# Two loads of x issued ahead of 24 small loads of weights at the start of a kernel of convolutions and attention

**Profile.** The page is one execution under the profiler, slowest core; times in us unless marked ns, Lnnn a source line. Parts: engine busy times, 40 slices in busy tenths (PEclk is TensorE's granted clock), DMA queues, the critical chain, the costliest instruction groups (busy, mean ns, idle before and its releaser), DMA issues.

```text
span 4000.2 us, 56479 instructions
## 1 busy us (share of the span) xinstructions
PE 3726.0 (93%) x21202; PEld 3089.2 (77%) x21202; DVE 3030.3 (76%) x2829; ACT 1624.1 (41%) x2912; POOL 210.4 (5%) x376
## 2 busy tenths in 40 slices
PE   4659999999999999999999999999999999999998
PEld 2347788968799687977889687996879778896977
DVE  7987978789777898679787897788986797853020
ACT  3412662237522564126622375225641266212430
POOL 1001000100001000010001000010000000010000
PEclk8879999999999999999999999999999999999999
DMA  4354222823156221732228221562217322260002
GB/s 111 99 148 106 64 63 43 216 63 76 35 120 171 55 67 39 175 99 64 63 44 214 63 76 37 120 169 57 66 39 177 96 65 63 46 166 27 1 7 30
DMA packets 164716, 344.11 MB, mean 86 GB/s; under 512 B 110336, under 2 KB 110576, under 8 KB 164432
## 3 DMA queue, kind: packets, MB, share of 16 engines
q1 hardware_dynamic: 141392, 255.36, 25.9%
q0 software_dynamic: 23040, 84.95, 9.6%
HBM read 189.27 MB, written 150.99 MB: 85 GB/s over the span
## 4 chain that ended last, share of the span: by engine, by line
PE 81%; DVE 10%; issue 5%; ACT 3%; DMA 1%; POOL 0%; SPq 0%; DVEq 0%; ACTq 0%; POOLq 0%
PE banks L936 15%; PE banks L937 15%; PE banks L942 15%; PE banks L951 7%; PE banks L974 6%; PE banks L1003 6%; PE banks L961 6%; DVE feat L702 5%; PE banks L1013 3%; PE banks L967 3%; PE banks L968 3%; DVE e_lo L725 2%; PE banks L990 1%; DMA feat<-feats_d 1%; ACT z L529 1%
## 5 line engine op out<-in xcount | busy, mean ns | idle before, releaser
L702 DVE SCALAR_TENSOR_TENSOR feat<-xin,w,feat 96x1536 f32<-96x1536 f32 x540 | 943.5, 1809 | 1.1
L936 PE MATMUL banks<-e_hi,a_hi 96*96 96x384 f32 x1728 | 597.6, 346 | 40.9 <-ACT a_hi L572 40.9
L936 PE MATMUL banks<-e_hi,wp_hi 96*96 96x384 f32 x1728 | 587.8, 341 | 22.5 <-DVE e_lo L828 11.5
L937 PE MATMUL banks<-e_lo,a_hi 96*96 96x384 f32 x1728 | 595.2, 345 | 0.0
L937 PE MATMUL banks<-e_lo,wp_hi 96*96 96x384 f32 x1728 | 586.8, 340 | 0.0
L702 DVE SCALAR_TENSOR_TENSOR feat<-xin,wh,feat 96x1536 f32<-96x1536 f32 x288 | 520.8, 1808 | 53.5 <-ACT feat L488 52.7
L702 DVE SCALAR_TENSOR_TENSOR feat<-xin,wv,feat 96x1536 f32<-96x1536 f32 x288 | 521.0, 1809 | 8.9 <-ACT feat L488 8.9
L500 ACT ACTIVATE sqjunk<-feat 96x1536 bf16<-96x1536 f32 x192 | 284.3, 1481 | 231.9 <-DVE feat L702 228.4
L563 ACT ACTIVATE res<-banks 96x768 f32<-96x768 f32 x96 | 77.6, 808 | 728.2 <-PE banks L942 728.2
L936 PEld LDWEIGHTS banks<-e_hi,a_hi 96*96 96x96 f32 x1728 | 287.0, 166 | 74.1 <-issue 35.0
L961 PEld LDWEIGHTS banks<-mats,z 96*96 96x96 f32 x3072 | 294.7, 168 | 60.6 <-issue 46.8
(11 more groups left out here) (145 smaller groups left out, 4844.9 us busy)
## 6 DMA issues: line engine op xcount, KB each, us to landing
feats_d<-feat SPq DMA_DIRECT2D x160, 576.0 KB, 4.1
feat<-feats_d SPq DMA_DIRECT2D x160, 576.0 KB, 6.7
feat<-in_x SPq DMA_DIRECT2D x48, 576.0 KB, 6.9
res<-in_x POOLq DMA_DIRECT2D x96, 288.0 KB, 4.0
out<-x POOLq DMA_DIRECT2D x96, 288.0 KB, 2.8
out<-res POOLq DMA_DIRECT2D x96, 288.0 KB, 4.4
xin<-in_x SPq DMA_DIRECT2D x32, 792.0 KB, 8.7
xin<-in_x SPq DMA_DIRECT2D x16, 684.0 KB, 10.3
```

What stands on the lines that cost most here:

```text
L702: dve.scalar_tensor_tensor(out=dst, in0=src, scalar=taps_w[d](k), in1=dst, op0=ALU.mult, op1=ALU.add).then_inc(tap_done, 1)
L936: pe.matmul(dst, whi[:, t, :], rows(e_hi, a0, n, dx), start=(t == CENTRE_FIRST[0]), stop=False)
L937: pe.matmul(dst, whi[:, t, :], rows(e_lo, a0, n, dx), start=False, stop=False)
```

**Starting point.**

- time, median of 3 runs: 3996.01 us (3994.72 to 4003.68)
- span of the profiled execution: 4000.2 us
- PE busy: 3726.0 us (93%)
- DVE busy: 3030.3 us (76%)
- ACT busy: 1624.1 us (41%)
- first image, VectorE idle before the third chunk's statistics: 9.86 us

**Reference program.**

```python
x = x + _L0_conv_ref(_gn(x), ...)   # four directional 7-tap convolutions, weighted by an attention, then a 3x3 convolution
x = x + _L1_conv_ref(_gn(x), ...)   # attention over channels with a Fourier branch, then a projection

def _gn(v, G=32, eps=1e-05):
    g = v.reshape(B_, G, C_ // G, H_, W_)
    m = jnp.mean(g, axis=(2, 3, 4), keepdims=True)
    s = jnp.var(g, axis=(2, 3, 4), keepdims=True)
    return ((g - m) / jnp.sqrt(s + eps)).reshape(v.shape)
```

**Change tried.** For the first image the 24 loads are issued behind the fourth chunk of x, not behind the second. Nothing else is touched.

```diff
                     sp.dma_start(feat[:, s], x[:, n * CR * W:(n + 1) * CR * W]).then_inc(feat_loaded[s], 16)
-                    if first_image(b) and n == 1:
+                    if first_image(b) and n == DIRS - 1:
                         for dst, src in loads:
                             sp.dma_start(dst, src).then_inc(w_loaded, 16)
```

**Outcome.** The kernel needs nearly the same time, 0.16% less.

| | before | after |
|---|---|---|
| time, median of 21 runs each, same chip | 3999.15 us (3991.97 to 4007.44) | 3994.54 us (3987.64 to 3997.88) |
| ratio, 95% interval | | 0.9984 [0.9978, 0.9991] |
| span of the profiled execution | 4000.2 us | 3988.6 us |
| start of the sixth chunk's statistics | 26.71 us | 23.39 us |

The kernel became 4.6 us faster by the medians, 0.12%; by the interval of the ratio 3.6 to 8.8 us. The 11.6 us between the two spans are not the change's worth: single executions of one kernel lie up to 15.5 us apart.

The account below looks back on a forecast made before the run. It took the first image's chain behind the sixth chunk of x as the bound; DMA idle time of 0.66 + 1.62 + 0.54 = 2.8 us, saved from 3996, gave 3993.2 us, range 3987.5 to 3998.5.

Parts of the forecast that it names:

- The loads hold x back by their issuing: Sync queue, first 33 us: 24 loads, some 11 us of issuing, hold the third chunk of x back to 13.21 us.
- The way to be slower that the prediction named: Small loads issue for 11 us from 13 us on; sixth chunk's statistics near 29 us, time 3998; slower had chance 0.04.
- The bytes are the same, so the gain is the DMA idle time, 2.8 us: DMA engines, 8 to 14 us: only the order differs; 2.8 us idle gets filled, sixth chunk arrives 2.8 us earlier.
- The weights come at about 18 us, in time for users that need them by about 26 us: First image's weights: landing later, perhaps at 18 us, costs nothing, as users need them by about 26 us.
- Time saved at the last chunk reaches the end whole: From the sixth chunk's statistics one chain runs through normalisation and taps, so the -2.8 us should reach the end.
- The spread of the runs is larger than the effect: Whole kernel time: the 2.8 us, 0.07% of 3996, is less than the 9 us spread of the runs before.

**Why the prediction was right, and where its argument was not.**

The prediction was 3993.2 us (3987.5 to 3998.5), 2.8 us less than the 3996.0 us then known for the kernel before, within 0.2%; measured were 3994.54 us, 4.6 us less than the 3999.15 us of the kernel before in the same session, with an interval of 3.6 to 8.8 us, and in a second session 2.5 us less (ratio 0.9995 [0.9986, 1.0003]).

**The main cause.** The first image's statistics need all six chunks of x, and two more of them now go ahead of the loads. In the records of the packets the sixth chunk's transfer starts at 19.11 us instead of 21.93, 2.8 us sooner: two transfers, 4.7 us together, no longer stand behind the loads, and x starts again behind them at 16.29 us instead of 14.43, 1.9 us later. The sixth chunk's statistics start at 23.39 and 23.63 us in two traces of the kernel after, and at 26.71 and 26.46 us in two of the kernel before: about 3.1 us sooner. (Two more runs of the new order, with 3.6 and 34.8 us of waiting put in behind this point, had 23.54 and 24.27 us.) What the medians of the first session show beyond these 3 us has no cause shown, and the second session does not repeat it.

- *The loads hold x back by their issuing.* Right. SyncE takes about 0.47 us for each of the 24, and in the kernel before, with the next chunk of x waiting behind them until 13.21 us, the DMA engines were busy for 0.67, 0.19 and 0.73 of the time from 8 to 14 us. The Trainium skill, page "DMA: Bandwidth & Descriptors", section "Issuing engines are not separate DMA queues", says that the sequencer's time to initiate a DMA is usually small relative to the DMA itself. For these loads the trace disagrees: at a share of 0.19 from 10 to 12 us, with one issue straight behind the other, the issuing was the limit. The way to be slower that the prediction named, loads that hold up x for 11 us more behind the chunks, did not come: with two chunks moved ahead x's first packet came 1.62 us behind its issue at 14.67 us.
- *The bytes are the same, so the gain is the DMA idle time, 2.8 us.* This step failed as an argument; that its number fitted was luck. With only one chunk moved ahead the share from 2 to 14 us rose from 0.79 to 0.96, 2.0 us less idle, and yet the sixth chunk's transfer started 1.39 us sooner and its statistics 0.84 us. With the loads put behind the first chunk instead the share fell to 0.61, 2.2 us more idle, and the transfer started 1.42 us later, the statistics 0.50 us. In a second trace of the kernel before the same sum of idle time from 8 to 14 us gives 3.3 us, not 2.8. In single traces of the four orders each chunk moved is worth 1.4 us at the start of that transfer (1.42, 1.39 and 1.43 us for the second, third and fourth chunk), and two make 2.8. A busy share is not an amount of work: the DMA engines of the kernel after moved 270 GB/s at a share of 1.04 from 8 to 10 us and 204 GB/s at 1.30 from 12 to 14. The bytes moved from 2 to 22 us, 4.08 MB before, 4.42 with one chunk moved ahead and 4.72 with two, come near the gain: 0.64 MB at 245 GB/s, the rate of the kernel before from 14 to 22 us, are 2.6 us.
- *The weights come at about 18 us, in time for users that need them by about 26 us.* Right: 18.55 us, when TensorE's wait for the last of them ended, and the first user on the chain, VectorE's `wp_lo`, began at 25.19 us.
- *Time saved at the last chunk reaches the end whole.* Right. With 34.8 us of waiting put in at that place in the kernel after, the normalisation started 35.8 us later (the sixth chunk itself came 0.9 us later in that run), the first image's last taps also came 35.8 us later, and the median of four runs was 35.3 us higher. With 3.6 us put in, which sets the start back to that of the kernel before and 0.6 us beyond it, the gain was gone: the kernel took 3.8 us more than the kernel before (ratio 1.0013 [1.0004, 1.0021]). The 3 us beyond those 0.6 are not explained, so a smaller worth of the new order beyond its earlier start is not shut out.
- *The spread of the runs is larger than the effect.* Right, and it can account for a part of the difference between 4.6 and 2.8 us. The first two traces differed by 11.6 us: 3.3 arose at the start, 1.4 while the first image's stored chunks were read back, the rest after 1400 us, in a trace with less time at 1.2 GHz, the lower of TensorE's two granted clocks (263 us against 297 by the clock records). Two traces of the unchanged kernel before differ by 2.7 us at the end of that reading back, two of the kernel after by 3.0. So reading back is scatter. Their time at the lower clock was 297 and 290 us before, 263 and 280 us after. In the second session the mean granted clock was 0.9650 of full speed over the 12 runs of the new order and 0.9657 over the 23 of the kernel before, so there the clock did not favour the new order. Whether the clock added a microsecond or two in the first session stays open.

**What to carry to other kernels.**

Where many small loads share an in-order issuing queue with the loads that start the critical chain, put the latter first, and count what is left to issue behind the small ones: in this kernel the gain was the transfers moved ahead (4.7 us for two), less the later restart of those that stayed behind (1.9 us). The bytes moved by a given time came nearer to it than the DMA share. A start that happens once in 4000 us is worth microseconds, whatever the share of its wait in the first slice of the profile.

**What the hardware showed that was not expected.**

The share of the DMA engines, which is the summed time of their packets over the time of 16 engines, passes 1 most while small packets are under way: in the kernel after it was 1.30 at 204 GB/s from 12 to 14 us, where about half of the packets had 384 bytes and none more than 768, beside 1.04 at 270 GB/s from 8 to 10 us with x's packets of 6144 bytes. The Trainium skill, page "DMA: Bandwidth & Descriptors", section "Two DMAs through the same engine are not ordered", says that descriptors of one queue start in order on a DMA engine but are pipelined. The share of 1.30 agrees, as 16 engines with one packet at a time could not pass 1.

And the last chunk of x needs 3.2 to 4.6 us from its first packet to its last, where the five chunks ahead of it need 2.5 to 3.3. That the transfers queued behind the last chunk lengthen it was argued only.
